# Last mixture of a decoder as one block: top-70 selection in two levels, rows gathered by token index, a dense scatter in three bf16 parts

## The edit

Normalisation, router, experts and store become one block with semaphores between engines and no barriers. Statistics come from bn_stats by tile. The top 70 are found in two levels: each of 128 rows (32 experts by 4 chunks of 448 tokens) finds its 72 best scores with their places, then 32 rows choose among 4 x 72; seven conditional shifts and a matmul join the chunks' lists. The lists go through DRAM, are turned into columns of token indices, and 18 indirect transfers issued from POOL fetch 128 rows each (128 features and 32 weights) from a table in DRAM. The experts work on columns of 70 in pairs as before; down now has the weights stationary. The results are turned back, weighted, split into three bf16 parts, and added into the four PSUM banks by tile of 128 slots against a bf16 mask (token number equals index) that DVE makes. Weights are loaded eight pairs ahead. The store follows each chunk's residual add. The core of the diff, cut:

```diff
-def store_stage(chip, src, out):
...
-def experts_by_slot(chip, weight_rows, slot_rows, slot_of, token_parts, CAP):
...
+def mixture_3(chip):
...
+    E, K, NS = 32, 2, 5
...
+    T = B * S
+    CAP = int(1.25 * T / E)
+    ROUNDS = -(-CAP // 8)
+    LAST = CAP - 8 * (ROUNDS - 1)
+    TOPS = 8 * ROUNDS
+    BITS = 7
+    BELOW = float(np.nextafter(np.float32(1e-6), np.float32(0.0)))
+    REACH = 2 ** (BITS - 1)
+    TC = NP_ // CH
+    SLOTS_ALL = E * CAP
+    TILES = -(-SLOTS_ALL // P)
...
+    ROW = P + E
+    PAIRS, SUBS, LOADS, DEEP = E // 2, 2, 2, 8
     BLOCKS = 2 * SUBS + 2
...
+    def finished(n):
+        if not 0 <= n < PAIRS:
+            return []
+        last = TILES if n == PAIRS - 1 else 2 * CAP * (n + 1) // P
+        return list(range(2 * CAP * n // P, last))
...
+        norm = Norm(chip, x, xn, True, squares, roots, (4, 5, 6, 7))
...
+            for n in range(DEEP):
+                load_weights(n)
...
+            sp.wait_ge(s["tokens_kept"], CH)
+            for a in range(2):
+                sp.dma_start(by_pair[a][:, :, 0:P], tokens[SP * a:SP * a + S]).then_inc(s["table_stored"], 16)
+            sp.wait_ge(s["weights_ready"], 1)
+            for a in range(2):
+                sp.dma_start(by_pair[a][:, :, P:ROW], weights[SP * a:SP * a + S]).then_inc(s["table_stored"], 16)
+            sp.wait_ge(s["lists_ready"], 1)
+            sp.dma_start(lists, list_rows[:]).then_inc(s["lists_stored"], 16)
+            sp.wait_ge(s["lists_stored"], 16)
...
+            for n in range(DEEP, PAIRS):
+                sp.wait_ge(s["down_done"], n - DEEP + 1)
+                load_weights(n)
+            for c in range(CH):
+                sp.wait_ge(s["added"], c + 1)
+                sp.dma_start(chip.out[:, CB * c:CB * c + CB, :], x[:, CB * c:CB * c + CB, 0:S]).then_inc(s["stored"], 16)
+            sp.wait_ge(s["stored"], 16 * CH)
...
+                norm.wait_scaled(pe, c)
+                for t in range(TC):
+                    mm = nc.tensor.transpose(ps[:, 4 + c, P * t:P * t + P], flat[:, CW * c + P * t:CW * c + P * t + P], chip.ident[:])
+                mm.then_inc(s["tokens_turned"], 1)
+                nc.tensor.matmul(ps[:, c, :], r1[:], flat[:, CW * c:CW * c + CW], start=True, stop=False, skip_group_check=True)
...
+            pe.wait_ge(s["few_weight"], 1)
+            for c in range(CH):
+                pe.wait_ge(s["few_ready"], c + 1)
+                nc.tensor.matmul(real(ps[:, c, :]), few_weight[:], few[c], start=False, stop=False, skip_group_check=True)
...
+            def turn_gathered(g):
+                if g:
+                    pe.wait_ge(s["gathered_kept"], g)
+                for i, j in enumerate(tiles_of(g)):
+                    pe.wait_ge(gathered_landed[j], 16)
+                    mm = nc.tensor.transpose(ps[:, TURN, P * i:P * i + P], gathered[:, j, 0:P], chip.ident[:])
+                mm.then_inc(s["gathered_turned"], 1)
...
+            def down(n):
...
                 for e in range(2):
                     for k in range(SUBS + 1):
+                        block_of, weight = (SUBS * e + k, w[u][:, e, k, 2, :]) if k < SUBS else (2 * SUBS + e, adapter[u][:, 2, :])
+                        mm = nc.tensor.matmul(ps[:, DOWN, CAP * e:CAP * e + CAP], weight, hidden[:, block_of, :], start=(k == 0), stop=(k == SUBS))
+                mm.then_inc(s["down_done"], 1)
...
+            def scatter(j):
+                pe.wait_ge(s["parts_ready"], j + 1)
+                pe.wait_ge(s["masks_ready"], j + 1)
+                r, first, last = slice(0, lines_in(j)), j == 0, j == TILES - 1
+                for k, c in [(k, c) for k in range(PARTS) for c in range(CH)] if not last else [(k, c) for c in range(CH) for k in range(PARTS)]:
+                    mm = nc.tensor.matmul(ps[:, c, 0:CT], parts[j % HANDS][r, k, :], masks[j % MASKS][r, CT * c:CT * c + CT],
+                                          start=(first and k == 0), stop=(last and k == PARTS - 1), skip_group_check=True)
+                    if last and k == PARTS - 1:
+                        mm.then_inc(s["summed"], 1)
+                if not last:
+                    mm.then_inc(s["scattered"], 1)
...
+            turn_gathered(0)
+            for n in range(PAIRS + 2):
+                if n < PAIRS:
+                    up(n)
+                    for g in range(groups_for(n), groups_for(n + 1) if n + 1 < PAIRS else groups_for(n)):
+                        turn_gathered(g)
+                for j in finished(n - 1):
+                    turn_result(j, n - 1)
+                for j in finished(n - 2):
+                    scatter(j)
+                if n < PAIRS:
+                    down(n)
...
+            pool.wait_ge(s["table_stored"], 4 * 16)
+            pool.wait_ge(s["names_ready"], 2)
+            for j in range(TILES):
+                nc.gpsimd.indirect_dma_start(gathered[:, j, :], None, table, bass.IndirectOffsetOnAxis(ap=names_u[:, j:j + 1], axis=0)).then_inc(gathered_landed[j], 16)
...
+                    nc.vector.bn_stats(halves[:, t, :], tokens[:, t, :])
+                nc.vector.tensor_reduce(stats[:, own_tiles, 1], tokens[:, own_tiles, :], AX_X, ALU.min)
+                nc.vector.tensor_reduce(stats[:, own_tiles, 2], tokens[:, own_tiles, :], AX_X, ALU.max).then_inc(s["stats_read"], 1)
...
+            step(nc.vector.tensor_copy(score_rows.rearrange("p (b s) -> p b s", s=S), real(ps[:, 0, :])))
             for n in range(ROUNDS):
+                eight = slice(8 * n, 8 * n + 8)
+                step(nc.vector.max(tops[:, eight], score_rows[:]))
+                last = nc.vector.max_index(places[:, eight], tops[:, eight], score_rows[:])
+                if n < ROUNDS - 1:
+                    step(last)
+                    step(nc.vector.match_replace(score_rows[:], tops[:, eight], score_rows[:], MARK))
...
+            dve.wait_ge(s["tops_back"], 1)
+            step(nc.vector.tensor_copy(all_tops[:, 0:CH * TOPS], ps[0:E, 2, 0:CH * TOPS]))
+            for n in range(ROUNDS):
+                step(nc.vector.max(row_top8[:], all_tops[:, 0:CH * TOPS]))
                 if n == ROUNDS - 1:
                     for k in range(LAST, 8):
+                        last = nc.vector.memset(row_top8[:, k:k + 1], spacer(k - LAST))
                     step(last)
+                step(nc.vector.match_replace(all_tops[:], row_top8[:], all_tops[:], MARK))
...
+            for b in range(BITS):
+                now, then = moving[b % 2], moving[(b + 1) % 2]
+                step(nc.vector.tensor_tensor(step_of[:], now[:, REACH - 2 ** b:REACH + TOPS - 2 ** b], now[:, REACH:], ALU.subtract))
+                last = nc.vector.scalar_tensor_tensor(then[:, REACH:], step_of[:], bits[:, b:b + 1], now[:, REACH:], ALU.mult, ALU.add)
...
+            def mask(j):
+                r = slice(0, lines_in(j))
+                if j >= MASKS:
+                    dve.wait_ge(s["scattered"], j - MASKS + 1)
+                nc.vector.tensor_scalar(masks[j % MASKS][r, :], token_names[r, :], names[r, j:j + 1], None, ALU.is_equal).then_inc(s["masks_ready"], 1)
...
+            def weigh(j, n):
+                r, k = slice(0, lines_in(j)), j % HANDS
+                dve.wait_ge(s["result_turned"], finished(n)[-1] + 1)
+                dve.wait_ge(s["slot_weights"], j + 1)
+                at = TURNED_AT + P * (j % 2)
+                nc.vector.tensor_scalar(whole[k][r, :], ps[r, DOWN, at:at + P], slot_weights[r, j:j + 1], None, ALU.mult).then_inc(s["weighted"], 1)
...
-NORMALISING = CROSS + [linear_attention_2, self_attention_0]
+NORMALISING = CROSS + [linear_attention_2, self_attention_0, mixture_3]
...
-        store_stage(chip, chip.x, out)
```

More of the change, by code:

```diff
@@ new lines, in mixture_3, with lines_in, groups_for, tiles_of @@
+    GROUP = 4 * P
+    TURN, GATE, UP, DOWN = 4, 5, 6, 7
+    TURNED_AT = 2 * P
+    def lines_in(j):
+        return min(P, SLOTS_ALL - P * j)
+    def finished(n):
[3 more added lines that the diff above has]
+        return list(range(2 * CAP * n // P, last))
+    def groups_for(n):
+        return (2 * CAP * (min(n, PAIRS - 1) + 1) - 1) // GROUP + 1
+    def tiles_of(g):
+        return range(GROUP // P * g, min(GROUP // P * (g + 1), TILES))
@@ L1890, in _ @@
         def _(sp):
-            for dst, name in ((slot, "slot"), (slot_names, "slot_names")):
-                sp.dma_start(dst[:], chip.dram[name]).then_inc(consts_landed, 16)
-            for n in range(PAIRS):
-                u = n % DEEP
[L1895 to L1901, removed]
+            for dst, name in ((r1, "L3_ffn_r1"), (r1s, "L3_ffn_r1_stats"), (r2, "L3_ffn_r2"), (rb, "L3_ffn_r1_b")):
+                sp.dma_start(dst[:], chip.dram[name]).then_inc(s["landed"], 16)
@@ new lines, in _, with load_weights @@
+            sp.dma_start(few_weight[:], chip.dram["L3_ffn_r1_few"].to_broadcast([P, P])).then_inc(s["landed"], 16)
+            for dst, name in ((lines, "m3_lines"), (lines_of_expert, "m3_lines_of_expert"), (expert_of_slot, "m3_expert_of_slot")):
```

(226 more changed lines are left out.)

329 lines of the change are left out of this document (133 added, 196 removed).

## The computation

```python
def _L3_ffn_ref(x, r1_w, r1_b, r2_w, w_up, w_down, a_up, a_down):
    E, G, TOPK = (32, 16, 2); HID, INTER, A_INTER = (128, 256, 128); SCALE = 0.05
    xf = x.reshape(-1, C)                       # T = 1792 tokens
    cap = int(1.25 * T / E)                     # 70
    ri = jnp.concatenate([xf, _stats(xf)], -1)  # mean, std, min, max, l2, share of |x| < 1e-6
    h = jax.nn.gelu(ri @ r1_w.T + r1_b, approximate=False)
    probs = jax.nn.softmax(h @ r2_w.T, -1)
    topp, topi = jax.lax.top_k(probs, TOPK)
    wnorm = topp / topp.sum(-1, keepdims=True)
    hit = topi[..., None] == jnp.arange(E)
    Wc = jnp.where(hit, wnorm[..., None], 0.0).sum(1)
    score = jnp.where(hit.any(1), probs, -jnp.inf)
    idx = jnp.argsort(-score, axis=0)[:cap].T   # the 70 best tokens of each expert
    w = weights of those tokens, 0 where not routed
    up = jnp.einsum('eci,eji->ecj', xf[idx], w_up)
    gate, upv = jnp.split(up, 2, axis=-1)
    ye = jnp.einsum('ecj,eoj->eco', jax.nn.silu(gate) * upv, w_down)
    out = jnp.zeros((T, C)).at[idx.reshape(-1)].add((w[..., None] * ye).reshape(-1, C))
    # and the adapters: the same gated form, one per two experts, weighted by 0.05 * w
    return out
x = x + _L3_ffn_ref(_layernorm(x), ...)
```

## Baseline

| | |
|---|---|
| time, median of 3 runs | 4168.08 us (4163.41 to 4168.54) |
| span of the profiled execution | 4144.5 us (the execution's own time is not recorded beside it) |
| last residual add of the stage ahead begins | 3737.61 us |
| router's block, first matmul (turning tokens) | 3752.81 us |
| logits done, DVE begins to choose | 3813.06 us |
| first round of MAX8 on the scores | 3833.09 us |
| slot numbers written, first gather on PE | 3894.62 us |
| first up matmul of the experts | 3903.22 us |
| one pair of experts, up to up (4000.38 to 4013.69 us) | 13.31 us |
| store of x issued | 4136.25 us |

### Profiler output for the unedited kernel

One profiled execution on the slowest core, in us unless ns is written; L12 is line 12 of the kernel. 1 busy time (PEld: TensorE's weight loads), 2 busy tenths in 40 slices (PEclk: granted clock), 3 DMA queues, 4 the chain that ended last, 5 costly groups with the idle time before them and its releaser, 6 DMA issues. The chain is left out here.

```text
span 4144.5 us, 113290 instructions
## 1 busy us (share of the span) xinstructions
PE 3601.2 (87%) x48430; PEld 2477.7 (60%) x48430; DVE 2557.7 (62%) x4445; ACT 2089.9 (50%) x2829; POOL 1558.0 (38%) x1829
## 2 busy tenths in 40 slices
PE   7886469999998898799999997988899999994498
PEld 5654137777776346567777773434467777772375
DVE  4523468877774454578777763345688777764753
ACT  3344437666665232266666663344466666662000
POOL 1100037666671000166667630003466667640000
PEclk9998779999998898999999997999999999995698
DMA  4071135656552340165665631101165665630496
GB/s 151 2 292 71 43 77 143 150 144 157 149 142 51 89 126 16 28 157 138 157 150 141 156 88 43 60 17 50 24 160 139 156 149 143 154 91 1 115 223 139
DMA packets 203257, 464.55 MB, mean 112 GB/s; under 512 B 87486, under 2 KB 94398, under 8 KB 202590
## 3 DMA queue, kind: packets, MB, share of 16 engines
q1 hardware_dynamic: 201342, 457.07, 42.8%
q10 hardware_dynamic: 1440, 0.52, 0.1%
HBM read 212.72 MB, written 1.72 MB: 52 GB/s over the span
## 5 line engine op out<-in xcount | busy, mean ns | idle before, releaser
L1496 DVE TENSOR_REDUCE x_bank_top<-ps 112x1 f32<-112x500 f32 x2304 | 1418.5, 671 | 464.4 <-PE ps L1215 457.8
L1353 ACT ACTIVATE x_probs_t<-ps 128x1344 f32<-128x1344 f32 x768 | 990.2, 1291 | 205.5 <-PE ps L1234 201.1
L1234 PEld LDWEIGHTS ps<-x_queries,x_keys 128*128 128x128 bf16 x9216 | 488.1, 98 | 313.6 <-issue 143.6
L1215 PE MATMUL ps<-x_keys,x_queries 96*112 96x500 bf16 x2304 | 634.0, 381 | 21.4 <-DMA x_queries<-x_query_part 16.3
L1234 PE MATMUL ps<-x_queries,x_keys 128*128 128x112 bf16 x9216 | 583.3, 213 | 23.1 <-ACT x_probs_t L1353 20.2
L1247 PE MATMUL ps<-x_probs_t,x_values 128*32 128x112 f32 x18432 | 487.4, 262 | 4.8 <-ACT x_probs_t L1353 4.8
L1247 PEld LDWEIGHTS ps<-x_probs_t,x_values 128*32 128x32 f32 x18432 | 440.8, 111 | 69.0 <-issue 63.5
L1429 POOL TENSOR_TENSOR x_key_part<-x_key_whole,x_nothing 128x500 bf16<-128x500 f32 x270 | 337.2, 1249 | 251.8 <-ACT x_key_whole L1338 251.8
L1433 POOL TENSOR_TENSOR x_key_part<-x_key_left,x_nothing 128x500 bf16<-128x500 f32 x270 | 340.3, 1260 | 21.2
L1215 PEld LDWEIGHTS ps<-x_keys,x_queries 96*112 96x112 bf16 x2304 | 259.2, 131 | 124.8 <-DVE x_bank_top L1496 32.6
L1203 PE MATMUL ps<-x_wv,x_ctx_t 128*128 128x128 f32 (+1 forms) x2304 | 332.4, 288 | 1.1 <-issue 0.9
(11 more groups left out here) (465 smaller groups left out, 4487.2 us busy)
## 6 DMA issues: line engine op xcount, KB each, us to landing
x_keys<-x_key_part SPq DMA_DIRECT2D x1152, 192.0 KB, 3.6
x_ctx_t<-in_ctx_t SPq DMA_DIRECT2D x96, 750.0 KB, 5.9
cm_ctx_n<-in_ctx_n SPq DMA_DIRECT2D x32, 768.0 KB, 5.8
cm_ctx_t<-in_ctx_t SPq DMA_DIRECT2D x32, 750.0 KB, 8.3
e_share<-m_weight_scratch SPq DMA_DIRECT2D x32, 490.0 KB
e_spread_out<-m_slot_scratch SPq DMA_DIRECT2D x32, 490.0 KB
x_queries<-x_query_part SPq DMA_DIRECT2D x558, 28.0 KB, 2.6
e_share<-m_weight_rows SPq DMA_DIRECT2D x32, 448.0 KB, 5.8
```

The source lines that it names most:

```text
L1215: nc.tensor.matmul(ps[0:RW, n, 0:KB], queries[i // 2 % 2][0:TALL, p, i % 2, :], keys[i % 2][0:TALL, p, KB * n:KB * n + KB], start=True, st ...
L1234: mm = nc.tensor.matmul(ps[:, turned_bank(i, p) + c // VC, RW * (c % VC):RW * (c % VC) + RW], keys[i % 2][:, p, KT * c:KT * c + KT], queri ...
L1353: nc.scalar.activation(probs_t[PROBS[p]].rearrange("k (n c) r -> k n (c r)", c=VC), ps[:, turned_bank(i, p):turned_bank(i, p) + VR, 0:VC * ...
L1496: nc.vector.tensor_reduce(bank_top[0:RW, p, n:n + 1], ps[0:RW, n, 0:KB], AX_X, ALU.max).then_inc(topped, 1)
```

## A guess before measuring

The prediction took PE to bound the experts. Savings of 104 us there, 25 + 9 + 17 ahead and 5 in the tail sum to 160 us, taken off the time of before: 4008 us, range 3978 to 4050 us.

## On the chip

Faster: a run takes 4.5% less time than it did.

| | before | after |
|---|---|---|
| time, median of 4 runs | 4167.25 us (4163.41 to 4168.54) | 3976.03 us (3974.50 to 3984.97) |
| ratio | | 0.9547, 95% interval 0.9525 to 0.9569 |
| span of the profiled execution | 4144.5 us | 3982.6 us |
| last residual add of the stage ahead begins | 3737.61 us | 3749.30 us |
| from there to the last logits read by DVE or ACT | 75.5 us | 46.4 us |

The kernel is 191 us faster. In the two profiled executions the stage is 173.6 us shorter: 107 us in the experts, 59 us ahead of them, 8 us behind.

What follows compares the result with a forecast made beforehand.

Steps and rivals of the forecast that it cites:

- The experts are bound by PE.: Experts' loop of before: PE sets its length, 213.9 of 226 us busy at a granted clock of 0.94.
- the predicted 104 us: Experts: saving claimed from their loop shrinking from 226 us to about 122 us.
- slow gathers on POOL: Experts: 18 gathers of 18 us each hold them for 324 us, time about 4210 us; chance of slower 0.03.
- The new loop: 226 us become 122 us.: Experts: less PE work on gather, spread and down, new scatter and transposes added; 7.6 us a pair.
- 51.9, 106.1 and 8: Experts, PE time saved: gather by marks 51.9 us, float32 spread 106.1, down with 70 instead of 128 columns perhaps 8.
- 47 and 8: Experts, PE time added: 18 tiles of 12 bf16 matmuls about 47 us, some 36 transposes about 8 us.
- 25 + 9 + 17 us less: Ahead of the experts: statistics and logits 25 us less, choosing passes and transposes 9, selection and joining 17.
- nothing for lists and gathers: Before the experts: list through DRAM, indices and first four gathers take about as long as old scratch, load and marks.
- the nine rounds: Selection: at a quarter of the length, with a third pass for places, about 17 us instead of 36 us.
- the second level: Selection: 8 us, followed by 9 us for the joining.
- The tail: 5 us.: End of the kernel: zero matmuls and a barrier go, saving 5 us.
- The sum, 160 us: Whole kernel: total saving claimed, 104 + 25 + 9 + 17 + 5 = 160 us.

## Looking back

### Why the direction held and the size did not

The main cause: the experts' loop of before was held by two things of about equal length, PE's matmuls and the loads of each pair. Two thirds of the bytes loaded were four rows broadcast by DMA. The change takes away these rows and about half of PE's work (213.9 us busy before, 113.1 after). With only one of three parts in the gather and one of four banks in the spread the kernel before took 4153.5 us, with the broadcast rows loaded for three pairs only 4140.3, with both cuts 4040.9, against a median of 4165.6 (one run each, where before's own runs lay between 4137.9 and 4181.3). From the first SiLU of the loop to the last, a pair took 13.8 and 15.1 us in two profiles of before, 14.7 with less on PE, 13.4 with fewer transfers, 8.2 with both. With four broadcast rows a pair put back, and weights loaded three pairs ahead again, the changed kernel took 4086.1 us, beside a run of before at 4154.6; without them it took 3976.0.

- *"The experts are bound by PE."* This step failed for the kernel before. It read PE's 213.9 of 226 us as the bound and passed over what the same line of the profile says of the transfers: a DMA share of 0.83 for the whole loop; it is 0.93 to 0.95 while loads are issued. Each pair loads 3.0 MB (4 x 70 x 1792 x 4 bytes and 0.98 MB of weights), 13.6 us at 220 GB/s, where PE needs 13.3 us. The change happens to drop the broadcasts too, since masks are made from token numbers that stay in SBUF, so the sum held by luck: had the new scatter kept the rows in DRAM, little of the predicted 104 us would have come: with the broadcasts put back, first SiLU to the end took 231.5 us, against 236.5 and 248.2 us in two profiles of before and 121.9 after. The rival that was named, slow gathers on POOL, was the wrong one.
- *The new loop: 226 us become 122 us.* It measured 120.8 us from the first up matmul to the last scatter. The terms named for it do not give 122: 226 less 51.9, 106.1 and 8, plus 47 and 8, is 115. That 122 lies so near the measured time is luck. The scatter took 43.9 us for the predicted 47, but down saved nothing to speak of: twelve of its matmuls took 1.33 us a pair with 128 columns before and 1.29 us with 70 after, 0.6 us in all for the predicted 8. A pair in the steady stretch took 5.98 us instead of 7.6. What was won there went into the start. From 3856 to 3886 us PE was busy 23.1 of 30 us at a granted clock of 0.53, near the lower of its two levels (1.2 GHz), after 2.2 busy us in the 12 us before, and the clock was 1.00 after; eight matmuls of 70 columns took 1.82 us there and 1.0 us later. In the second pair PE stood still for 5.5 us, mostly through a stop of 4.0 us ahead of ACT's SiLU. PE's waits for gathers, 6.4 us in all, lie ahead of the first up matmul.
- *Ahead of the experts 25 + 9 + 17 us less (statistics and logits, choosing, selection), and nothing for lists and gathers.* Measured 29.0 + 9.8 + 13.5 + 6.5, 58.8 for 51. Selection and joining gave less than forecast: the nine rounds took 18.3 us (3805.92 to 3824.24) for 17, the second level 9.4 for 8. The gathers were put at 2.2 us each; one lands 2.5 us after its issue, but they overlap and start 1.25 us apart.
- *The tail: 5 us.* Measured 7.7 us.
- *The sum, 160 us, subtracted from the measured time of before.* In the two profiled executions the stage gave 173.6 us, 13.6 more than the sum. The rest of the 191 us lies in which executions were profiled: that of before spans 4144.5 us, while its later runs have a median span of 4163.8 us (4165.55 less 1.8); that of after, with 3982.6 us, is the longest of its four. Ahead of the stage, where nothing was changed, it took 3749.3 us, that of before 3737.6 us. So the 23.6 us between the time and the span of before are not time that a profile leaves out: the later runs of before lie 1.8 us above their own spans. A second profile of before's experts, taken of the kernel before with only the drain at its very end left out, was 12 us longer there, at 194 to 212 GB/s where the first had 215 to 234. So the time of 4008 us missed by 32 us, and the range's lower end by 2 us.

What each part of the 59 us ahead of the experts is worth was read from the two traces alone and not tried on its own. There the changed kernel has a new wait. The share of values below 1e-6 moved to POOL, three passes for each of four chunks, and PE's matmuls on it end the wait of the statistics. Groups from 3750 to 3800 us (busy, mean ns, idle before and its releaser):

```profile
L2158 POOL TENSOR_SCALAR m_results<-xn_lead 128x448 f32<-128x448 f32 x4 | 6.8, 1712 | 6.6 <-DVE xn_lead L169 6.3
...
L1990 PE MATMUL ps<-m_results,m_few_weight 128*128 128x448 f32 x8 | 5.4, 786 | 5.9 <-POOL m_results L2162 5.9
L2162 POOL TENSOR_SCALAR m_results<-m_results 128x448 f32<-128x448 f32 x4 | 5.4, 1342 | 0.3
```

DVE and ACT have the statistics ready at 3775.5 us; POOL's last pass ends at 3779.6 us, and only then does PE go on. By these times a faster pass on POOL could give at most about 4 us there, an estimate that no run tried.

### What to carry to other kernels

A loop in which one engine is busy all the time has shown one bound, not the only one: read the DMA share and rate in the same line, multiply out the bytes of an iteration, and price a change by the longer of the two that stay. Broadcasting a row to many partitions costs its bytes on every partition (490 KB for a row of 7 KB to 70); a comparison against numbers that stay in SBUF moved none. Where single runs of a kernel spread by 1%, set the span of the profiled execution beside the spans of the timed runs before subtracting one from the other.

### What the runs showed of the hardware

Loads of weights alone run 1.7 to 2 times as fast as the mix with rows broadcast to 70 partitions, with the DMA engines about as busy. The DMA view of before from 3912 to 4020 us (GB/s in 40 slices):

```profile
GB/s 334 220 212 210 263 311 210 204 195 320 251 198 212 204 298 242 202 199 200 275 220 199 196 206 273 214 211 201 203 258 230 203 192 207 257 229 205 199 205 253
```

The slices between the peaks, mostly rows, lie near 200 GB/s. In the changed kernel, from 3760 to 3770 us, where weights of several pairs are loaded and no rows, the engines moved 398 GB/s on the mean (338 to 442 in slices of 0.25 us). Broadcasting as such does not seem to explain the difference: the row of token names, spread to 128 partitions (896 KB), landed 5.3 us after its issue, in a stretch (3754 to 3759 us) in which it and the loads beside it moved 322 GB/s. What slows rows to 70 partitions was not separated. The Trainium skill, page "DMA: Bandwidth & Descriptors", section "Specifications", puts the limit of HBM for a core at about 358 GB/s. By that figure the 3.0 MB of a pair of before would take an estimated 8.4 us; with little work left on PE a pair took 14.7 us, and the weights alone ran above the figure, so the measured rates decide.

A gather by 128 indices of 640 bytes occupies POOL for 0.95 us and lands 2.5 us after its issue (median). The twelfth took 1.72 us, while DVE made its first mask (3861.93 to 3863.08 us, 1.15 us):

```profile
3860.92 0.95 POOL L2166 DMA_INDIRECT m_gathered<-m_token_table,m_names_u  x1 [0.30 <-issue]
3862.18 1.72 POOL L2166 DMA_INDIRECT m_gathered<-m_token_table,m_names_u  x1 [0.30 <-issue]
3864.20 0.94 POOL L2166 DMA_INDIRECT m_gathered<-m_token_table,m_names_u  x1 [0.30 <-issue]
```

With the broadcasts put back and with the scatter doubled, the gather beside the first mask took 1.74 and 1.54 us. The Trainium skill, page "SBUF — State Buffer", section "SBUF: two separate sides", says that a two-port operation of VectorE locks GpSimd out of the port by which it writes the descriptors of its own transfers. The three runs are in line with that; that the mask is such an operation no run here shows.

One stop has no explanation. In the second pair ACT begins its SiLU 4.0 us after PE's last up matmul, and the trace names no releaser that it knows:

```profile
3873.36 0.52 ACT L2137 ACTIVATE m_silu<-ps 128x420 f32<-128x420 f32 x1 [6.89 <-remote]
```

It stands in the same pair of both runs derived from the changed kernel (6.84 and 6.88 us idle), each time about 2 us after POOL's last gather ends. The queue that loads instructions moved nothing from 3860 to 3880 us, so no such load accounts for it; the cause stays open.
